# Gains and gates of a conditioned transformer pair: one transfer of 64 rows per sequence instead of one per tile

## The edit

Where one transfer took a source of [2 sequences, 64 repeats, row] into 128 partitions, there are two transfers, each of a source of [64 repeats, row] into the 64 partitions of one sequence. The consumers wait for twice the count. The bytes are the same; there are 8 `a_gain`, 8 `f_gain` and 16 `l_gate` issues instead of 4, 4 and 8.

```diff
--- before.py
+++ after.py
@@ -782,8 +782,10 @@
                 return
             sp.wait_ge(m.gammas_stored, 16 * 2)
             reuse(sp, branch_made, t, 4)
-            sp.dma_start(gain[:, t.n % 4 - 1:t.n % 4 + 1].rearrange("p t c -> p (t c)"),
-                         over_tokens(m.gammas[:, 0, (t.n - 1) * C:(t.n + 1) * C])).then_inc(gain_here[(t.n // 2) % 2], 16)
+            to = gain[:, t.n % 4 - 1:t.n % 4 + 1].rearrange("p t c -> p (t c)")
+            for s in range(SEQ):
+                sp.dma_start(to[s * L:(s + 1) * L], over_tokens(m.gammas[s:s + 1, 0, (t.n - 1) * C:(t.n + 1) * C])
+                             ).then_inc(gain_here[(t.n // 2) % 2], 16)
 
         def stack_qk(t):
 
@@ -1098,7 +1100,7 @@
             a = t.slot(2)
             dve.wait_ge(proj_done, t.n + 1)
             reuse(dve, x_updated, t, 2)
-            dve.wait_ge(gain_here[(t.n // 2) % 2], (t.n // 4 + 1) * 16)
+            dve.wait_ge(gain_here[(t.n // 2) % 2], (t.n // 4 + 1) * 16 * SEQ)
             dve.tensor_tensor(branch[a][:], ps_y, gain[:, t.slot(4)], ALU.mult).then_inc(branch_made, 1)
 
         def outputs(t):
@@ -1202,7 +1204,7 @@
 def over_tokens(rows):
 
 
-    return rows[:, None].to_broadcast([SEQ, L, rows.shape[1]])
+    return rows.to_broadcast([L, rows.shape[1]])
 
 
 def by_tile(columns, t):
@@ -1281,7 +1283,9 @@
 
             after(sp, m.rows_made, 3 * (t.n < 2))
             reuse(sp, branch_made, t, 2)
-            sp.dma_start(flat(gain[a][:]), over_tokens(m.gammas[:, 1, t.n * T * C:(t.n + 1) * T * C])).then_inc(gain_here[a], 16)
+            for s in range(SEQ):
+                sp.dma_start(flat(gain[a][:])[s * L:(s + 1) * L], over_tokens(m.gammas[s:s + 1, 1, t.n * T * C:(t.n + 1) * T * C])
+                             ).then_inc(gain_here[a], 16)
 
         return [
             (load_gain, (12, 18, 30, 31)),
@@ -1470,7 +1474,7 @@
             a = t.slot(2)
             dve.wait_ge(fc2_done, t.n + 1)
             reuse(dve, x_updated, t, 1)
-            dve.wait_ge(gain_here[a], (t.n // 2 + 1) * 16)
+            dve.wait_ge(gain_here[a], (t.n // 2 + 1) * 16 * SEQ)
             dve.tensor_tensor(branch[:], ps_y, gain[a][:], ALU.mult).then_inc(branch_made, 1)
 
         return [
@@ -1653,7 +1657,9 @@
 
             after(act, attention.branch_made, TILES * (t.n == 0))
             reuse(act, branch_made, t, 4)
-            act.dma_start(gate[t.slot(4)][:], over_tokens(gates[:, t.n])).then_inc(gate_here[t.slot(4)], 16)
+            for s in range(SEQ):
+                act.dma_start(gate[t.slot(4)][s * L:(s + 1) * L], over_tokens(gates[s:s + 1, t.n])
+                              ).then_inc(gate_here[t.slot(4)], 16)
 
         def store(t):
 
@@ -1861,7 +1867,7 @@
             a = t.slot(2)
             dve.wait_ge(out_done, t.n + 1)
             reuse(dve, x_updated, t, 2)
-            dve.wait_ge(gate_here[t.slot(4)], (t.n // 4 + 1) * 16)
+            dve.wait_ge(gate_here[t.slot(4)], (t.n // 4 + 1) * 16 * SEQ)
             dve.tensor_tensor(branch[a][:], ps_out, gate[t.slot(4)][:], ALU.mult).then_inc(branch_made, 1)
 
         def y_statistics(t):
```

## The computation

```python
ada = silu(cond) @ ada_w.T + ada_b                  # one row per sequence
gamma1, gamma2, scale1, scale2, shift1, shift2 = split(ada, 6)
x = x + attention(_ln(x) * (scale1 + 1) + shift1) * gamma1
x = x + ffn(_ln(x) * (scale2 + 1) + shift2) * gamma2
...
h = linear_attention(x, cond)                       # second layer
x = x + cond[:, None, :] * h                        # its gate is cond itself
```

## The kernel as it stood

| | before |
|---|---|
| time, median of 3 runs | 213.51 us (211.79 to 221.9) |
| profiled execution: its own time, its span | 211.93 us, 210.2 us |
| spans of the eight cores | 203.4 to 210.2 us |
| TensorE busy (matmul) | 163.6 us, 78% |
| VectorE busy | 144.5 us, 69% |
| ScalarE busy | 101.6 us, 48% |
| GpSimd busy | 104.6 us, 50% |
| DMA | 22742 packets, 16.53 MB, mean 79 GB/s |

### One profiled run, no edit

How to read it: one execution, slowest core, us unless ns; L and a number is a source line. 1 busy time by engine, 2 the same in 40 slices (tenths; PEclk the granted TensorE clock), 3 DMA queues, 4 the chain that set the end, 5 groups by cost and what they waited for, 6 DMA issues and landing times. The chain is left out here.

```text
span 210.2 us, 4192 instructions; the slowest of 8 cores (203.4 to 210.2 us)
## 1 busy us (share of the span) xinstructions
PE 163.6 (78%) x1414; PEld 122.6 (58%) x1426; DVE 144.5 (69%) x370; ACT 101.6 (48%) x249; POOL 104.6 (50%) x152
## 2 busy tenths in 40 slices
PE   0711999869029968479979999979999988797953
PEld 0611539536026656368868878757888865475731
DVE  3149698997602878847386897695479758878860
ACT  5024058144205948146961592585487726625210
POOL 8121827697104488544164746363446353373671
PEclk9999999669955999979999999979999999999995
DMA  4899902112358264445100100111000000012221
GB/s 70 163 360 357 300 34 48 22 51 74 86 123 219 75 135 91 114 106 130 56 11 0 50 3 20 44 53 39 3 0 0 3 0 0 3 42 61 74 76 50
DMA packets 22742, 16.53 MB, mean 79 GB/s; under 512 B 13985, under 2 KB 19649, under 8 KB 22465
## 3 DMA queue, kind: packets, MB, share of 16 engines
q1 hardware_dynamic: 20240, 13.89, 24.1%
q10 hardware_dynamic: 2482, 2.39, 4.2%
HBM read 10.93 MB, written 1.08 MB: 57 GB/s over the span
## 5 line engine op out<-in xcount | busy, mean ns | idle before, releaser
L1399 PE MATMUL ps_qk<-w_fc,f_h_split 128*128 128x256 bf16 x192 | 22.0, 273 | 0.0
L1399 PEld LDWEIGHTS ps_qk<-w_fc,f_h_split 128*128 128x128 bf16 x192 | 18.8, 98 | 2.2
L1305 POOL TENSOR_TENSOR f_h_split<-f_h,f_h_split 128x256 bf16<-128x256 f32 x16 | 13.0, 818 | 10.9 <-DVE f_h_split L1458 10.9
L1030 PE MATMUL ps_qk<-w_qkv,a_x_split 128*128 128x512 bf16 x43 | 14.7, 490 | 4.1 <-POOL a_x_split L855 2.1
L933 ACT ACTIVATE a_e<-ps_s,minus_shift 128x1024 f32<-128x1024 f32 x8 | 8.9, 1114 | 10.3 <-PE ps_s L1008 10.2
L1008 PE MATMUL ps_s<-a_q_stack,a_k_stack 96*128 96x64 bf16 x128 | 6.1, 208 | 9.7 <-DMA a_q_stack<-a_qk_t 9.1
L1383 PE MATMUL ps_qk<-f_x_split,w_fc 128*128 128x256 bf16 x96 | 12.2, 277 | 0.8 <-ACT f_h L1342 0.8
L1383 PE MATMUL ps_qkt<-f_x_split,w_fc 128*128 128x256 bf16 x96 | 12.7, 286 | 0.0
L855 POOL TENSOR_TENSOR a_x_split<-a_x_t,a_x_split 128x256 bf16<-128x256 f32 x8 | 5.8, 724 | 13.3 <-ACT a_x_split L888 13.2
L1155 DVE TENSOR_TENSOR a_qk<-ps_qk,b_qk 128x512 f32<-128x512 f32 x8 | 5.5, 686 | 9.9 <-PE ps_qk L1030 9.8
L1030 PEld LDWEIGHTS ps_qk<-w_qkv,a_x_split 128*128 128x128 bf16 x48 | 5.6, 123 | 11.2 <-issue 6.5
(11 more groups left out here) (188 smaller groups left out, 494.3 us busy)
## 6 DMA issues: line engine op xcount, KB each, us to landing
s_fc_full<-in_fc_w SPq DMA_DIRECT2D x2, 1024.0 KB, 8.6
s_w_ada<-in_ada_w SPq DMA_DIRECT2D x3, 512.0 KB, 11.2
a_k_stack<-a_qk_t SPq DMA_DIRECT2D x24, 64.0 KB, 2.5
a_q_stack<-a_qk_t SPq DMA_DIRECT2D x12, 128.0 KB, 2.4
a_v_pairs<-a_v SPq DMA_DIRECT2D x16, 68.0 KB, 2.1
a_gain<-gammas SPq DMA_DIRECT2D x4, 256.0 KB
f_gain<-gammas SPq DMA_DIRECT2D x4, 256.0 KB
l_gate<-in_cond ACTq DMA_DIRECT2D x8, 128.0 KB
```

Source lines behind the costliest of these rows:

```text
L1030: last = pe.matmul(ps_qk[:, :], x1_split[a][:, xs, c, :], m.w_qkv[:, ws, c, 0:2 * C], start=(i == 0 and c == 0), stop=(i == 2 and c == NC_ ...
L1305: pool.tensor_tensor(h_split[t.slot(2)][:, LO, 2 * pair + 1], h[pair % 2][:, 1], h_split[t.slot(2)][:, HI, 2 * pair + 1], ALU.subtract).th ...
L1399: last = pe.matmul(ps_y[:, i], h_split[a][:, hs, f, i * P:(i + 1) * P], m.w_fc2[:, ws, f], start=False, stop=(f == F_CHUNKS - 1 and k == 2))
```

## Expected

Taken as latency-bound where the first scores wait for stacks queued behind gain loads on two DMA engines: 211.9 - 8.5 (idle) - 3 (clock) - 1 (later gains) + 1.5 (extra issues) = 200.9 us; predicted 201 us, between 196 and 208.

## Measured

The kernel now needs 5.9% less time.

The changed kernel takes 200.28 us (median of four runs, 199.49 to 200.87) against 213.44 us for the kernel before, measured again beside it: the ratio is 0.9405, with a 95% interval of 0.9337 to 0.9473. The ratio compares undisturbed runs alone, so it isn't the quotient of the two medians. The profiled execution took 200.87 us; its slowest core (now core 6) has a span of 199.1 us.

What follows compares the result with a forecast made beforehand.

Steps and rivals of the forecast that it cites:

- The wait for the first stacks: Before the first scores: about 8.5 us of TensorE idle time vanish; scores start near 52 to 53 us instead of 61.57.
- Two engines, and the queue behind them: Loads ahead of the first stacks: dealt to two of 16 engines, 768 KB at about 50 GB/s, some 15 us.
- The extra issues on SyncE: On SyncE before the first stacks: three extra issues at 0.57 us each, 1.7 us, fall before 43.54 us.
- The clock: TensorE after the first scores: about 3 us of slow, half-clock matmuls vanish if the clock stays up.
- The later gains: Later a_gain loads: they delay stacks less, as TensorE has other work; 1 us saved.
- The gates: ScalarE's eight extra issues: the first replace a 5.30 us block, the last four cost 2.3 us; counted as 1.5 us cost.
- The other side: SyncE's queue is full from the stacks' own small pieces: nothing gained, extra issues add about 3 us, 215 us; slower: 0.03.

## Looking back

### Why the prediction was right, and which of its terms were not

The forecast was 201 us, between 196 and 208, and the measured 200.28 us lies 0.7 us from it. That it lies so close is partly luck: the sum started from the profiled execution of 211.9 us, 1.5 us below the median of 213.44, and took off 11.0 us where the medians differ by 13.2. The main cause is what the prediction named: a load whose source has two sequences outermost runs on two of the 16 DMA engines, and the stacks of queries and keys queue behind it. In the kernel before, the three loads in front of the first stacks moved about two pieces at a time for 17.4 us on the slowest core, with a DMA share of 0.13. Splitting these three alone took the kernel from 214.39 to 204.62 us; splitting all but these three left it at 210.0 us; and two transfers per load that still had both sequences outermost made it 226.97 us.

- **The wait for the first stacks.** Forecast: 8.5 us of idle time vanish, the scores start near 52 to 53 us. Measured: 8.45 us on the mean of the cores, 0.58 of them from an earlier start; from the first gain's issue to the scores it was 23.79 us before and 15.92 after, and 15.91 in a second trace of the changed kernel. The scores start at 51.41 us on the slowest core, without waiting. Right, and shown by putting the three loads back whole, which brought 8.46 us of waiting back.
- **Two engines, and the queue behind them.** Forecast from a DMA share of 0.13 at 51 GB/s, with some 15 us for the 768 KB. Measured: 17.4 to 18.1 us on the eight cores, 2.07 pieces in flight, and 5.4 to 7.4 us once split. The count of packets agrees in every kernel: 30 more for each load split by sequence, 130 more for each load cut by columns into two transfers that keep both sequences outermost (the data pieces double, +128, and two transfers on 2 engines add 2 more than one). The Trainium skill, page "DMA: Bandwidth & Descriptors", section "Rules for kernel authors", says in general that an outermost dimension of fewer than 16 confines the whole transfer to at most so many engines; the share of 0.13 in both kernels with two sequences outermost agrees.
- **The extra issues on SyncE.** The prediction named 1.7 us for three more issues ahead of the stacks and left them out of its sum without a reason. They cost nothing: on the mean of the cores the first stack is issued 6.1 us after the first gain before and 6.0 us after, as the extra issues fall into time in which SyncE waits for queries and keys.
- **The clock.** Forecast: about 3 us. Measured: 1.19 us between the first scores and the first a_branch (the product of an attention branch with its gain). This is the term that was most too large. On the slowest cores the matmuls of that stretch were indeed busy 2.6 us less, as the two rows below show, but the stretch became only 1.64 us shorter (16.43 to 14.79 us), since TensorE, now at full clock, stands idle for 2.64 us of it instead of 1.65: the time saved in busy matmuls isn't the time saved on the path.

The stretch in the kernel before, then in the changed one (length; busy TensorE, weight loads, VectorE, ScalarE, GpSimd; granted clock, DMA share, GB/s):

```profile
61.57:78.00 16.43, 14.78 (x154) 10.63 (x157) 9.35 (x18) 10.41 (x22) 8.47 (x9) 0.81 0.57 142
```

```profile
51.41:66.20 14.79, 12.15 (x156) 9.00 (x156) 12.76 (x26) 11.22 (x24) 9.56 (x10) 1.00 0.58 140
```

- **The later gains.** Forecast: 1 us, as TensorE has other work. Measured: the stretch from there to the first f_branch (the same product in the feed-forward part), where they act, shortens by 1.49 us with the whole change (37.24 to 35.75). With the later ones split and the first three whole it shortens by 1.85 us (to 35.39), and with the first three split already, splitting the later ones takes off 2.90 us (38.65 to 35.75). So the size was too low, by 0.5 to 1.9 us. What wasn't foreseen is that these loads cost more once the first ones are out of the way: TensorE's wait for the next stacks grew from 1.06 to 2.10 us on the mean of the cores. Why it grew isn't shown.
- **The gates.** Forecast: a net cost of 1.5 us on ScalarE. Measured: none in the traces, and 0 to about 1 us in the times. With the gains split and the gates left whole the kernel took 200.70 us, with all split 200.76 us on the same chip; the ratios to the kernel before, 0.9365 and 0.9412, overlap in their intervals and don't exclude 1.5 us. The cost in the last stage is there (1.0 us, with the extra issues in the chain, and on six of eight cores a fall of the clock), but the middle gives back as much (54.86 us between the first and last f_branch, not 55.98).
- **The other side.** The prediction's rival, that the queue was full from the stacks' own pieces, is refuted: the same stacks are issued in 6.0 us once the loads in front are spread.

So the sum came out by terms of both signs: the clock gave 1.8 us less than forecast, the gates took 1.5 us less by the traces and the later gains gave 0.5 us more. Between the first and last f_branch the first pair of traces differs by 1.90 us, 0.78 more than the 1.12 us that came from the gates with the gains already split. Most of that goes with the clock: this stretch is some 2 us longer on the cores on which the clock falls in it, four of eight in the kernel before and one of eight with the gates whole and the gains split. Which two engines the whole loads used can't be seen in the profile.

### What to carry to other kernels

Look at the outermost dimension of both sides of each load, a broadcast's source above all: a DMA share near a small multiple of 1/16 in a stretch with a large load (here 0.13) is the sign that it is dealt to few engines, and two issues of half the rows can then be far cheaper than one. Here no engine waited for a gain itself; the price was paid by the transfers behind it on the same queue, so look at the issue times behind such a load, not only at its own consumer. Splitting a load that is issued in an engine's own instruction stream costs one more issue each time, here 0.5 to 0.6 us: split where something queues behind, and measure where nothing does.

### What the runs showed of the hardware

- A load on few engines also holds the engine that issues. Three gates of 128 KB took ScalarE 5.26 us to issue, seven halves of gates on two engines 11.83 us, and its next instruction stood idle for 5.03 and 11.61 us; on SyncE two issues behind whole loads took 7.73 us instead of 1.3.
- A transfer behind such loads can move most of its pieces at once and still not be done: of the first a_k_stack's 512 pieces 448 moved from 49.13 to 49.57 us, and by the counts the other 64 not before 56.79 us, when the loads were nearly through.
- The length of the pieces may count where two engines do the work: with a DMA share of 0.13 they moved 51 GB/s in a stretch with pieces of 2 KB and 44 GB/s in one with pieces of 1 KB. That is one stretch each, and in the last 2 us of the second it was 48 GB/s.
- Each transfer adds a packet for each engine that it uses, so the count of packets alone tells on how many engines a load ran; forecast so, it was right to the packet in four kernels (22832, 22982, 23132 and 24822).
